# Two attention stages rebuilt: 32-row float32 head slots, value products by chunk, new engine orders

## The edit

- SyncE, start: fewer input loads; the q and k weights are loaded as given and put into their new column order by GpSimd copies.
- Layer 0: the scores of the two halves of the heads are issued together, alternating over four 32-row groups.
- Both layers: the value products of a chunk are issued when that chunk is masked. Two heads share a 32-row output slot, so all 16 heads fill 128x512 outputs; one ACT copy and four transposes per batch follow in place of two copies and eight.
- Layer 1: the bf16 pieces are gone. q and k lie in 16-column float32 slots (8 values and one column for the maximum), pairs of heads share 32 rows, and K has two masked copies. The untransposed scores come in six parts of 128x1024, each issued between the matmuls of one score chunk on the other two row groups. The causal term is added with one matmul per bank. VectorE writes the negated maxima straight into the slots. Scores keep PSUM banks 0 and 1, the maxima take banks 2 and 3.
- The router products come one batch step later, and the order of the stages is new on all engines.

```diff
-SLOT = (32, 64)
+SLOT = 16
...
-        pieces = sb("pieces", [P, 3, 512], bf16)
...
-        Qx = sb("Qx", [P, 2 * H * 64], bf16)
-        Kx = sb("Kx", [P, 2 * H * 64], bf16)
+        QKx = sb("QKx", [P, 2 * 2 * 2 * H * SLOT])
+        QKs = QKx[:, :].rearrange("p (i t k h n) -> p i t k h n", i=2, t=2, k=2, h=H)
...
+        QTm = [QT[i][:, 0:4 * S].bitcast(f32) for i in range(2)]
+        QTx = QTa[:, 0:4 * S].bitcast(f32)
...
+        MAXIMA = ((1, 0), (1, 1), (0, 0), (0, 1), (0, 2), (1, 2))
...
+                def copy_slots(b):
+
+                    wait(act, q["tq_psum"], b.index(2, -2))
+                    act.wait_ge(q["qkv_psum"], b.index(2, 2))
+                    nc.scalar.activation(QKs[:, b.parity, :, :, :, 0:HD].rearrange("p t k h d -> p t (k h) d"),
+                                         ps[:, 4:6, 0:2 * D].rearrange("p t (h d) -> p t h d", d=HD), ACT.Copy).then_inc(q["qkv_ready"], 1)
+                    wait(act, q["v_ready"], b.index(1, -1))
+                    nc.scalar.activation(qkv[b.parity][:, :, 2 * D:3 * D], ps[:, 4:6, 2 * D:3 * D], ACT.Copy).then_inc(q["qkv_ready"], 1)
 
...
+                def copy_o(b):
+
+                    for f in range(2):
+                        act.wait_ge(q["pv_psum"][f], b.index(3, 3))
+                    wait(act, q["ot_psum"], b.index(1, 0))
+                    nc.scalar.activation(oT[0][:, 0:2 * S], ps[:, 6, :], ACT.Copy).then_inc(q["o_ready"], 1)
...
+                def score_pair(b, kind):
+
+                    if kind == 0:
+                        pe.wait_ge(q["qk_ready"], b.index(2, 2))
+                    for f in range(2):
+                        wait(pe, q["tanh_done"][f], b.index(3, kind))
+                    n = 2 if kind < 2 else 4
+                    for v in range(n):
+                        for f in range(2):
+                            for i in range(2):
+                                rows = slice(64 * f + 32 * i, 64 * f + 32 * i + 32)
+                                if kind < 2:
+                                    last = nc.tensor.matmul(ps[:, 2 * f + i, v * S:(v + 1) * S], KTf[b.parity][rows, 2 * kind + v, 0:P],
+                                                            QTf[b.parity][rows, :], start=True, stop=True)
+                                else:
+                                    last = nc.tensor.matmul(ps[:, 2 * f + i, v * P:(v + 1) * P], KTf[b.parity][rows, v, P:S],
+                                                            QTf[b.parity][rows, P:S], start=True, stop=True)
+                            if v == n - 1:
+                                last.then_inc(q["score_psum"][f], 1)
+
...
+                def four_groups(b, c, m):
+
+
+                    x = b.plus(1)
+                    scored, maximal = c is not None and b.exists(), m is not None and x.exists()
+                    if scored:
+                        half, kind = c // 3, c % 3
+                        wait(pe, q["exp_done"][(c + 5) % 6 // 3], b.index(3, kind) if kind > 0 or half == 0 else b.index(3, 3))
+                        if c == 0:
+                            pe.wait_ge(q["qk_ready"], b.index(1, 1))
+                    if maximal:
+                        if m == 0:
+                            pe.wait_ge(q["qa_ready"], x.index(1, 1))
+                            pe.wait_ge(q["k_ready"], x.index(1, 1))
+                        wait(pe, q["max_done"], x.index(6, m))
...
+                        half_x, kind_x = MAXIMA[m]
+                        n = 2 if kind_x < 2 else 4
+                    for v in range(4):
...
+                            if scored and kind < 2 and v < 2:
+                                rows = slice(64 * half + 32 * i, 64 * half + 32 * i + 32)
+                                last = nc.tensor.matmul(ps[:, i, v * S:(v + 1) * S], KTf[b.parity][rows, 2 * kind + v, 0:P],
+                                                        QTm[b.parity][rows, kind * S:(kind + 1) * S], start=True, stop=True)
+                            if scored and kind == 2:
+                                rows = slice(64 * half + 32 * i, 64 * half + 32 * i + 32)
+                                last = nc.tensor.matmul(ps[:, i, v * P:(v + 1) * P], KTf[b.parity][rows, v, P:S],
+                                                        QTm[b.parity][rows, (v // 2) * S + P:(v // 2 + 1) * S], start=True, stop=True)
+                        if scored and i == 1 and v == (1 if kind < 2 else 3):
+                            last.then_inc(q["score_psum"][half], 1)
+                        for i in range(2):
+                            if maximal and kind_x < 2 and v < 2:
+                                rows = slice(64 * half_x + 32 * i, 64 * half_x + 32 * i + 32)
+                                nc.tensor.matmul(ps[:, 2 + i, v * S:(v + 1) * S], QTx[rows, kind_x * S + P:(kind_x + 1) * S],
+                                                 KTf[x.parity][rows, 2 * kind_x + v, :], start=v == 0, stop=False)
+                            if maximal and kind_x == 2:
+                                rows = slice(64 * half_x + 32 * i, 64 * half_x + 32 * i + 32)
+                                nc.tensor.matmul(ps[:, 2 + i, v * P:(v + 1) * P], QTx[rows, (v // 2) * S:(v // 2) * S + P],
+                                                 KTf[x.parity][rows, v, 0:P], start=v == 0, stop=False)
+                    if maximal:
+                        for i in range(2):
+                            diagonal = ps[:, 2 + i, :].rearrange("p (v n) -> p v n", v=n)
+                            last = nc.tensor.matmul(diagonal[:, :, diagonal.shape[2] - P:], identb[:, :],
+                                                    causal[:, :].unsqueeze(1).to_broadcast([P, n, P]), start=False, stop=True)
+                        last.then_inc(q["max_psum"], 1)
...
+                    for e in range(2):
+                        for r4 in range(4):
+                            h = 8 * f + 2 * r4 + e
+                            v = Vx[b.parity][:, :, :, :].rearrange("p t h n -> p t (h n)")[:, :, 32 * h - 16 * e:32 * h - 16 * e + 32]
+                            first, second = place(f, e, r4)
+                            o = ps[32 * r4:32 * r4 + 32, 6, f * S:(f + 1) * S]
+                            if kind == e:
+                                last = nc.tensor.matmul(o, v[:, 0, :], probs[f][:, first:first + S], start=f == 0 and kind == 0, stop=False)
+                            if kind == 2:
+                                last = nc.tensor.matmul(o[:, P:S], v[:, 1, :], probs[f][:, second:second + P], start=False,
+                                                        stop=f == 1 and e == 1)
+                    last.then_inc(q["pv_psum"][f], 1)
...
+                def transposed_o(b):
+
+                    pe.wait_ge(q["o_ready"], b.index(1, 1))
+                    wait(pe, q["attn_ready"], b.index(1, 0))
+                    wait(pe, q["logits_ready"], b.index(1, 1 - OTHERS))
+                    for t in range(2):
+                        for f in range(2):
+                            last = nc.tensor.transpose(ps[:, 7, t * S + f * P:t * S + (f + 1) * P], oT[0][:, f * S + t * P:f * S + (t + 1) * P],
+                                                       identf[:, :])
...
+                        stage(0, score_pair, 0)
...
+                        four_groups(b, 0, None)
+                        stage(1, transposed_q)
+                        stage(-1, values, 1, 2)
+                        four_groups(b, 1, 0)
+                        stage(2, transposed_h)
+                        stage(-1, transposed_o)
+                        stage(0, values, 0, 0)
+                        four_groups(b, 2, 1)
+                        stage(2, qkv_products, 0)
+                        stage(2, qkv_products, 1)
+                        stage(-1, transposed_y)
+                        four_groups(b, 3, 2)
+                        stage(0, values, 0, 1)
+                        stage(-1, projection)
+                        four_groups(b, 4, 3)
+                        stage(0, values, 0, 2)
+                        stage(-3, transposed_h2)
+                        four_groups(b, 5, 4)
+                        stage(0, values, 1, 0)
+                        four_groups(b, None, 5)
+                        stage(2, transposed_k)
+                        stage(0, values, 1, 1)
                         stage(-3, router_logits)
-                        stage(2, transposed_h)
-                        stage(0, scores_by_rows, 1)
-                        stage(-1, values, 1)
-                        stage(0, scores_by_rows, 2)
...
-                def split(b, part):
-
-                    qk = qkv[b.parity][:, :, 0:2 * D]
-                    v2 = lambda t: t[:, :].rearrange("p (t n) -> p t n", t=2)
-                    pc = [v2(pieces[:, i, :]) for i in range(3)]
-                    c = Chain(dve, q["pieces_dve"], PIECES, b.index)
-                    if part == 0:
```

(76 more changed lines are left out.)

538 lines of the change are left out of this document (202 added, 336 removed).

## The computation

```python
# layer 0
q, k, v = (split_heads(x @ w.T) for w in (w_q, w_k, w_v))
q = rms_norm(q); k = rms_norm(k)
scores = einsum('bhqd,bhkd->bhqk', q, k) / sqrt(8)
scores = tanh(scores / 50.0) * 50.0
probs = softmax(where(causal, scores, -inf))
y = einsum('bhqk,bhkd->bhqd', probs, v) @ w_o.T
# layer 1: no norm of q and k, no tanh
att = softmax(where(causal, einsum('bhqd,bhkd->bhqk', q, k) / sqrt(8), -inf))
y = einsum('bhqk,bhkd->bhqd', att, v) @ w_proj
```

## The kernel as it stood

| quantity | value |
|---|---|
| median of three executions | 2416.17 us |
| the profiled execution, its own time | 2415.43 us |
| span of its profile | 2413.6 us |
| granted TensorE clock, mean | 0.897 |
| PE busy | 1846.2 us (76%) |
| DVE (VectorE) busy | 1485.4 us (62%) |
| ACT (ScalarE) busy | 1287.3 us (53%) |
| POOL (GpSimd) busy | 1262.0 us (52%) |
| chain that ended last | PE 40%, DVE 21%, issue 13%, ACT 12%, DMA 10%, POOL 3% |

### One profiled run, no edit

The page is one execution under the profiler, slowest core; times in us unless marked ns, Lnnn a source line. Parts: engine busy times, 40 slices in busy tenths (PEclk is TensorE's granted clock), DMA queues, the critical chain, the costliest instruction groups (busy, mean ns, idle before and its releaser), DMA issues.

```text
span 2413.6 us, 53494 instructions
## 1 busy us (share of the span) xinstructions
PE 1846.2 (76%) x16508; PEld 1389.6 (58%) x16508; DVE 1485.4 (62%) x4429; ACT 1287.3 (53%) x2219; POOL 1262.0 (52%) x1622
## 2 busy tenths in 40 slices
PE   3888988886469999567777777877777259999980
PEld 1666666664158888445555555555555128888770
DVE  5666666666931212268888888888887863333326
ACT  2989888894432222146565566556565243333326
POOL 3555555554044444356656665665643026777770
PEclk7999999997579999779999999999999559999995
DMA  2110111110046666310111110110100035666657
GB/s 51 33 41 29 39 36 32 39 27 16 0 117 183 190 188 182 90 32 24 35 31 27 34 30 26 35 30 26 33 18 18 5 98 170 189 200 194 186 147 209
DMA packets 134092, 186.42 MB, mean 77 GB/s; under 512 B 22619, under 2 KB 106847, under 8 KB 134000
## 3 DMA queue, kind: packets, MB, share of 16 engines
q1 hardware_dynamic: 107568, 145.66, 19.6%
q0 software_dynamic: 17728, 35.43, 6.5%
q10 hardware_dynamic: 8704, 4.20, 0.6%
HBM read 154.73 MB, written 31.39 MB: 77 GB/s over the span
## 4 chain that ended last, share of the span: by engine, by line
PE 40%; DVE 21%; issue 13%; ACT 12%; DMA 10%; POOL 3%; ACTq 1%; DVEq 1%; SPq 0%; POOLq 0%
DMA probs_all<-exp 8%; PE ps L1097 7%; ACT tanh L690 5%; PE ps L1121 5%; PE ps L921 4%; PE ps L880 3%; PE ps L1107 3%; PE ps L853 3%; PE ps L894 2%; DVE mxr L1308 2%; PE ps L959 2%; PE ps L923 2%; PE ps L984 2%; ACT KT_all L679 1%; DVE permA L1479 1%
## 5 line engine op out<-in xcount | busy, mean ns | idle before, releaser
L482 POOL TENSOR_SCALAR_AFFINE_SELECT probs_all<-probs_all 128x512 f32<-128x512 f32 (+1 forms) x384 | 304.3, 792 | 470.4 <-ACT probs_all L694 273.7
L1097 PE MATMUL ps<-xT,probs_all 128*128 128x256 f32 x1136 | 281.2, 391 | 43.3 <-DMA probs_all<-exp 27.5
L694 ACT ACTIVATE probs_all<-ps 128x1024 f32<-128x1024 f32 x192 | 192.8, 1022 | 124.8 <-PE ps L939 124.0
L1097 PEld LDWEIGHTS ps<-xT,probs_all 128*128 128x128 f32 x1136 | 206.6, 192 | 82.9 <-issue 38.3
L1507 DVE COPY xT<-ps 128x256 f32<-128x256 f32 x142 | 60.3, 424 | 307.7 <-PE ps L1085 307.7
L921 PE MATMUL ps<-KT_all,QTa 128*128 128x128 bf16 (+1 forms) x1024 | 194.9, 263 | 67.1 <-DVE KT_all L1300 29.1
L690 ACT ACTIVATE tanh<-ps 128x1024 f32<-128x1024 f32 x192 | 195.3, 1017 | 39.6 <-PE ps L880 39.6
L1121 PE MATMUL ps<-probs_all,tanh 128*128 128x128 f32 x1704 | 214.0, 275 | 1.8 <-DVE yo L1523 1.2
L1121 PEld LDWEIGHTS ps<-probs_all,tanh 128*128 128x128 f32 x1704 | 207.6, 192 | 6.1 <-issue 1.5
L692 ACT ACTIVATE probs_all<-tanh 128x1024 f32<-128x1024 f32 x192 | 203.0, 1057 | 6.0
L779 ACT ACTIVATE tanh<-ps 128x1024 f32<-128x1024 f32 x71 | 72.7, 1024 | 241.0 <-PE ps L1121 222.7
(11 more groups left out here) (227 smaller groups left out, 4330.9 us busy)
## 6 DMA issues: line engine op xcount, KB each, us to landing
probs_all<-exp SPq DMA_DIRECT2D x71, 707.0 KB
probs_all<-exp SPq DMA_DIRECT2D x71, 512.0 KB
modB<-mod_dram SPq DMA_DIRECT2D x64, 192.0 KB, 3.1
y_dram<-yo SPq DMA_DIRECT2D x71, 128.0 KB, 4.0
modF<-mod_dram SPq DMA_DIRECT2D x64, 128.0 KB, 3.3
h_dram<-hB SPq DMA_DIRECT2D x64, 128.0 KB, 2.9
probs_all<-y_dram SPq DMA_DIRECT2D x32, 256.0 KB, 3.8
X<-x SPq DMA_DIRECT2D x32, 128.0 KB, 2.4
```

The source lines that it names most:

```text
L482: nc.gpsimd.affine_select(out=v, in_=v, compare_op=ALU.is_ge, fill=0.0, base=0, pattern=[[0, v.shape[1]], [1, P]], channel_multiplier=-1). ...
L694: nc.scalar.activation(dst, src, ACT.Exp, scale=QK_SCALE).then_inc(q["exp_done"], 1)
L1097: last = nc.tensor.matmul(o[:, f * ST:(f + 1) * ST], we[j.slot(4)][:, f * P:(f + 1) * P], xT[j.phase % 2][:, :], start=True, stop=True)
```

## Measured

Run time went down by 3.3%.

The changed kernel took 2337.35 us (median of four, 2333.61 to 2339.07) against 2416.28 us before (also a median of four): a ratio of 0.9667, 95% interval 0.965 to 0.9684, or 79 us less. I had forecast 2216 us, 200 us less. It is faster, by two fifths of what I said, and outside my range.

A forecast was written before the change was run, and what follows sets the result against it. Layer 0 was taken as bound near ACT's work, layer 1 by a loop of six rounds of maximum matmuls and reductions; expert parts stay. 2416 - 40 - 160 = 2216 us, range 2140 to 2290.

The forecast's parts named there:

- forecast 16.7 to 15.4 us a batch: Layer 0 attention: new period near ACT's own work, PE no longer a second limit; 1.3 us times 32, about 40 us saved.
- forecast 26.2 to 21.2 us a batch: Layer 1 attention: the bound moves from DVE's work to a loop of six maxima rounds taking about 21.2 us.
- the term of 160 us: Layer 1 attention: saving of 5.0 us a batch times 32.
- The 21.2 us: Layer 1 loop: matmuls about 9, causal matmuls 2.7, reductions 7.3, q transposes and copies some 2.3 us.
- the rounds of matmuls on four groups: Layer 1 loop: float32 score and maximum matmuls, 13.6 us at two groups, brought down to about 9 by four.
- Start and drain: Start and drain of the kernel: change by a few us either way.
- The strongest way to slower: Layer 1: four groups overlap no better than two, 30 us a batch, about 2500 us in all; chance of slower 0.05.

## Afterwards

### Why the prediction was wrong

**What made the 79 us.** All of it comes from the attention of layer 1: from its first to its last exp 804.1 us became 711.0, while layer 0 went from 517.6 to 530.8. The main cause is that float32 scores and maximum scores run side by side on four 32-row groups, which pays for the step away from the bf16 pieces and all their work on VectorE and ScalarE. With the same matmuls on two row groups the kernel took 2513.59 us, 176 more than the changed kernel and about 100 more than the old one. Some 60 of the 176 us come from batches that ran at a lower clock, and the other 116 are still more than the whole gain: on two groups the change would have made the kernel slower. With the old chain of five small VectorE operations put back behind the maxima it took 2393.93 us, so that the freed chain carries up to 57 us of the gain. What the other parts gave (the splitting into pieces dropped, the value products by chunk, the new stage orders of layer 1) was not measured one by one.

**Layer 0: forecast 16.7 to 15.4 us a batch, measured 16.2 to 16.6. This step failed.** I took ScalarE's busy time as the floor and counted on the order lists to let it be reached, since PE had become lighter. PE did: sixteen score records take about 1.1 us, the time of eight before. But I did not read GpSimd's new list, and put the waits and the clock at nothing. The list has the addition of the attention result to X, which waits 2.5 us for VectorE, ahead of two masks, and PE's value products now wait for each chunk's mask. PE then idled 2.5 us in a batch, and its clock fell to a mean of 0.63 for the next 4.6 us. The clock is what cost the time: with either order of these stages, batches of the new layer 0 took 14.9 to 15.05 us at a mean clock of 1.00 and 16.5 to 16.6 at 0.90, and with the addition ahead of the masks 18.16 at 0.81. With that addition moved behind the masks the kernel took 2285.58 us, 52 less, and layer 0 14.7 us a batch. The gain of layer 0 was there, larger than forecast (16.2 to 14.7), and one line of an order list held it back.

**Layer 1: forecast 26.2 to 21.2 us a batch, measured 25.1 to 22.2. Direction and main mechanism right, the term of 160 us mis-sized: 93 measured.** The forecast saving was 5.0 us in each of 32 batches. The middle batches did take 26.15 us before, but 22.4 after, so that 3.75 us were saved in them, and 40 of the missing 67 us lie there. The other 27 us lie at the ends of the stretch: the first and the last batches took 22.2 to 25.5 us before the change already, so that 26.2 did not hold for all 32.

The 21.2 us were a sum of rounds, reductions and transposes, each waited for in full, and that loop is not what sets the pace. VectorE's work fell from 22.4 to 14.4 us a batch, as forecast, and the rounds of matmuls on four groups took about 7.6 us where I had put 9. But with every reduction cut to half its columns only 15 us were saved, where that sum asks for 102. PE's other stages hide most of the reductions, and a second loop, through GpSimd's gathers and its combine to the fourth mask, is nearly as long. With half reductions and the combine behind that mask another 29 us went. So 21.2 lay near 22.4 by luck: reductions that are mostly hidden were counted in full, and the rest of PE's own list (171 of 200 us busy in all) and GpSimd's order were left out.

**Start and drain: a few us either way.** Right: the first exp came 4 us earlier, and the time from a layer's last exp to its first routing step, with the router products one batch step later, grew from 21.7 to 23.3 us in layer 0 and from 20.0 to 23.4 in layer 1.

**The strongest way to slower** was four groups that overlap no better than two, at about 2500 us. It did not happen. The kernel with two groups took 2513.59 us, so the condition was well put, but the price came near by luck: I had 30 us a batch in layer 1 and a gain of 40 us in layer 0, and the run had 27.8 us (about 26.1 without the batches at a lower clock) and no gain in layer 0.

### What to carry to other kernels

When a change splits a hand-over into smaller ones (value products by chunk instead of by half), read the in-order list of the engine that feeds it, and ask of each stage in it what it waits for: one stage with a late input, ahead of many small ones, cost 52 us here. A sum of loop parts is a forecast only once the other in-order engines' loops have been added up too; with 3.2 us a batch taken off the first loop, the middle batches became shorter by no more than 0.4 us. Look at PE's granted clock of each batch before putting a loss down to a wait. And multiply a period by the number of batches only after looking at the batches at both ends; here they were up to 4 us shorter than one in the middle.

### What the runs showed of the hardware

- **A short wait of PE can cost through the clock more than by its length.** Gaps of 1 to 2.5 us in a batch stood before stretches of 4.5 us at a mean granted clock of 0.62 or 0.63, in which a group of matmuls took 2.09 us instead of 1.15. Without the gap, layer 0's clock was 1.00 instead of 0.88, with PE busy for 109.61 of 140 us instead of 111.81 and with more instructions done (1452 instead of 1270). Not every gap does this: layer 1 of the changed kernel has one of 1.10 us (before 1368.09) and ran at 1.00 all the same. And a busy PE is no sign of the higher clock: with the matmuls on two row groups a batch of 43.50 us ran at 0.50 with PE busy for 42.51 us.
- **Order in the program matters little between free row groups.** With four score matmuls ahead of the maxima in the program the trace shows both kinds starting within 30 ns and the round at 1.10 us; with eight ahead it took 1.62 instead of 1.09 us. The Trainium skill ("TensorE: Matmul & The Clock Gate", The mechanism) says that matmuls start and end strictly in program order; these start times differ from that, and the length of the round bears them out.
- **Small VectorE operations took longer beside GpSimd's.** VectorE in layer 0 had 285 instructions in 140 us after and 308 before, but was busy for 104.8 us after and 91.6 before. Two groups of it in that stretch, changed kernel:

```profile
L1199 DVE TENSOR_SCALAR hB<-X,mvB,roots 128x128 f32 x17 | 13.5, 830 | 1.5 <-DVE hF L1199 1.0
...
L1173 DVE TENSOR_SCALAR roots<-ms 128x64 f32<-128x64 f32 x8 | 7.3, 912 | 0.0
```

The first took 444 ns before and the second 187. In the trace they now fall on GpSimd instructions: one L1173 ran from 278.75 to 279.48 while GpSimd's L498 ran from 278.71 to 279.43. The Trainium skill ("SBUF — State Buffer", SBUF: two separate sides) says that some VectorE operations and GpSimd share a pair of ports which one of them holds for a whole instruction; the trace agrees, though no run here took GpSimd's instruction away. Within one trace the same operation shows both lengths: with the addition moved behind the masks, L1173 on 128x64 took 182 ns in the 14 cases with no GpSimd instruction beside it and 1045 ns in the other 21. Not every overlap costs: the 128x128 operation that writes hF stayed at 337 ns beside GpSimd in 20 cases of the changed kernel.
